# One-hots of four tiles in one comparison, weights turned block by block, and transfers moved around the message stage

### What is the reference?

```python
def sage_conv(x, src, dst, Wl, bl, Wr):
    summed = segment_sum(x[src], dst); cnt = segment_sum(ones, dst)
    mean = summed / maximum(cnt, 1.0)[:, None]
    return mean @ Wl.T + bl + x @ Wr.T

h = relu(layernorm(x))
h = relu(sage_conv(h, src, dst, Wl0, bl0, Wr0))
h = relu(sage_conv(h, src, dst, Wl1, bl1, Wr1))
x = x + h
h = relu(layernorm(x))
m = relu(concat([h[src], edge_attr]) @ W1.T + b1) @ W2.T + b2
agg = segment_sum(m, dst)
gi, gh = agg @ W_ih.T + b_ih, h @ W_hh.T + b_hh        # parts r, z, n
r, z = sigmoid(i_r + h_r), sigmoid(i_z + h_z)
n = tanh(i_n + r * h_n)
h_new = (1 - z) * n + z * h
out = x + h + gamma * (h_new - run_mean) * rsqrt(run_var + 1e-5) + beta
```

### Which lines change?

One-hots: the numbers 1..128 and 1..320 are laid out once for four tiles (448 halves each); each tile's place and key are written out as marks, two copies for every 64 numbers; one comparison of 128 x 1,792 fp16 elements makes the one-hots of four tiles, in two, later three buffers. Raw weights: loaded, transposed and stored in blocks of 128 columns (five buffers in, six out) instead of whole; ih_n and ih_z are no longer turned ahead, but loaded raw into the staging buffer and transposed at the r and n gates. x + h2 is stored node tile by node tile as it is made, before it waited for gate biases and for hh_r; the gate biases are loaded after the edges and summed by GpSimd. The r gate waits for the low parts of 512 nodes at a time.

```diff
+TB = 4
+NB = -(-FULL // TB)
+ROWS = (P + NT * AW) // 64
+PLACE_ROWS = P // 64
+HOT_BUF = [b % 2 if b < 6 else (b - 4) % 3 for b in range(NB)]
+RI = 5
+RO = 6
-TURNED = ["Wl1", "Wr1", "W1a", "W2", "hh_r", "ih_r", "ih_n", "hh_n", "ih_z", "hh_z"]
+TURNED = ["Wl1", "Wr1", "W1a", "W2", "hh_r", "ih_r", "hh_n", "hh_z"]
-RAW_TILES = [15, 18, 21, 24, 26, 28, 32, 34, 36, 38, 40, 42, 44, 46]
-RAW_TILES += [48 + 11 * c + k for c in range(9) for k in (2, 5, 8)]
+RAW_TILES = [13, 16, 19, 21, 24, 26, 28, 32, 34, 38, 40, 44, 46] + [50 + 5 * c for c in range(20)]
...
+            def load_raw(m):
+                if m >= RI:
+                    sp.wait_ge(S["raw_pe"], m - RI + 1)
+                w, k = (TURNED[RAW[m][0]], RAW[m][1]) if m < len(RAW) else ("Wr0", m - len(RAW))
+                sp.dma_start(raw[m % RI][:, :, :],
+                             weight_rows[w][:, k * P:(k + 1) * P].rearrange("(b p) k -> p b k", p=P))\
+                  .then_inc(raw_loaded[m % RI], 16)
...
-            sp.wait_ge(S["x1_made"], NT)
-            for t, a in ((br_b, b_ih[0:D]), (bz_b, b_ih[D:2 * D]), (za[0], b_hh[0:D]), (za[1], b_hh[D:2 * D])):
-                sp.dma_start(t[:, :], a.partition_broadcast(P)).then_inc(S["gate_bias"], 16)
-            stage_weights("hh_r")
-            for n in range(NT):
+            for n in range(NT):
+                if n == NT // 2:
+                    stage_weights("hh_r")
                 sp.wait_ge(S["xh_made"], n + 1)
                 sp.dma_start(xh_stash[:, n, :], xt[:, n, :]).then_inc(S["xh_stored"], 16)
...
             stage_weights("ih_r")
-
+            for j in range(2):
+                sp.wait_ge(p_stored[j], 16 * (NT // 2))
+            for t, a in ((br_b, b_ih[0:D]), (bz_b, b_ih[D:2 * D]), (va[0], b_hh[0:D]), (va[1], b_hh[D:2 * D])):
+                sp.dma_start(t[:, :], a.partition_broadcast(P)).then_inc(S["gate_bias"], 16)
...
+            def make_marks(a, b):
+                dve.tensor_copy(marks[:, a:b, 0:2 * PLACE_ROWS],
+                                places[:, a:b].unsqueeze(2).to_broadcast([P, b - a, 2 * PLACE_ROWS]))
+                link(dve.tensor_copy(marks[:, a:b, 2 * PLACE_ROWS:2 * ROWS],
+                                     keysA[:, a:b].unsqueeze(2).to_broadcast([P, b - a, 2 * (ROWS - PLACE_ROWS)])))
...
-            def tile_hots(t):
-                if t >= RB:
-                    dve.wait_ge(S["hot_used"], t - RB + 1)
-                dve.tensor_scalar(hot_b[t % RB][:, :], iota16[:, 0:P], placeF[:, t:t + 1], None, ALU.is_equal)
-                dve.tensor_scalar(hot_k[t % RB][:, :], iota16[:, :], keyA[:, t:t + 1], None, ALU.is_equal)\
-                   .then_inc(S["hot_ready"], 1)
+            def one_hots_of(b):
+                if HOT_FREE[b]:
+                    dve.wait_ge(S["hot_used"], HOT_FREE[b])
+                mark = marks[:, TB * b:TB * (b + 1), :].rearrange("p t (r e) -> p (t r) e", e=2).unsqueeze(2)
+                dve.tensor_tensor(hots[HOT_BUF[b]][:, :].rearrange("p (r i e) -> p r i e", i=32, e=2),
+                                  numbers[:, :, :].rearrange("p t (r i e) -> p (t r) i e", i=32, e=2),
+                                  mark.to_broadcast([P, TB * ROWS, 32, 2]), ALU.is_equal).then_inc(S["hot_ready"], 1)
...
             pe.wait_ge(S["split_lo"], END_RAW["ih_r"])
-            pe.wait_ge(S["agg_f"], 3 * KC)
-            pe.wait_ge(S["agg_lo"], 3 * KC)
             for n in range(NT):
                 if n >= 2:
                     r_state(n)
+
+                if n % KC == 0:
+                    pe.wait_ge(S["agg_lo"], KC * (n // KC + 1))
+                if n < KC:
+                    job("ih_n", n)
                 product(bank[n % 2], nodes(RT, n), weights("ih_r"), start=False).then_inc(S["r_done"], 1)
...
                 product(bank[4 + n % 2], nodes(hT, n), weights("hh_n")).then_inc(S["n_done"], 1)
+                if n < KC:
+                    job("ih_z", n)
```

More of the change, by code:

```diff
@@ L51 @@
 TRIPLE_OF = [range(GA * g, min(GA * (g + 1), FULL)) for g in range(NA)]
-RB = 8
+TB = 4
[3 more added lines that the diff above has]
+HOT_BUF = [b % 2 if b < 6 else (b - 4) % 3 for b in range(NB)]
+HOT_FREE = [max([TB * (c + 1) for c in range(b) if HOT_BUF[c] == HOT_BUF[b]], default=0) for b in range(NB)]
+SOON = 24
+RI = 5
+RO = 6
 GENERAL_AT = 20
@@ L68 @@
 JOBS += [("h2", n) for n in range(NT)]
+LN_CHUNKS = [(0, NT), (0, NT - 2), (NT - 2, NT)]
+JOBS += [("ih_n", k) for k in range(KC)]
+JOBS += [("ih_z", k) for k in range(KC)]
 JOB = {name: i for i, name in enumerate(JOBS)}
-LN_CHUNKS = [(0, NT), (0, NT - 2), (NT - 2, NT)]
-TURNED = ["Wl1", "Wr1", "W1a", "W2", "hh_r", "ih_r", "ih_n", "hh_n", "ih_z", "hh_z"]
+TURNED = ["Wl1", "Wr1", "W1a", "W2", "hh_r", "ih_r", "hh_n", "hh_z"]
+LATER = ["Wl1", "Wr1", "W1a", "W2", "hh_r", "ih_r", "ih_n", "hh_n", "ih_z", "hh_z"]
 BLOCKS = {w: KC for w in TURNED}
@@ L91 @@
 ADD_LAG = 2 * GA + 1
-STORED = [16 * (i // 2 + 1 + (i % 2 == 0 and i >= 2)) for i in range(len(TURNED))]
+LO_LAG = 5
 SLOT = {"Wl0": "A", "Wr0": "B", "Wl1": "A", "Wr1": "B", "W1a": "A", "W1b": "E", "W2": "B", "hh_r": "A",
@@ L155, in build_gnn @@
         W1b_lo = misc("W1b_lo", [P, D], f32r)
-        ring = Part(w1b_at, 4 * KB)
-        hot_b = [ring(f"hot_b{j}", [P, P], f16) for j in range(RB // 2)]
-        hot_k = [ring(f"hot_k{j}", [P, NT * AW], f16) for j in range(RB // 2)]
+        hots = [Part(w1b_at, 4 * KB)("hots0", [P, TB * ROWS * 64], f16)]
         W1b_done = Part(w1b_at, 4 * KB)
@@ L178, in build_gnn @@
         leaving = Part(slots.at + 16 * KB, 16 * KB)
-        outgoing = [leaving(f"outgoing{j}", [P, KC, D], f32) for j in range(2)]
+        outgoing = [leaving(f"outgoing{j}", [P, D], f32) for j in range(RO)]
         slot = {s: (slots(f"slot{s}_hi", [P, KC, D], f32r), slots(f"slot{s}_lo", [P, KC, D], f32r))
@@ L185, in build_gnn @@
         stage = stage_part("stage", [P, KC + 1, D], f32)
-        raw0 = Part(stage_at, 10 * KB)("raw0", [P, KC, D + ED], f32)
+        raw_part = Part(stage_at, 10 * KB)
+        raw = [raw_part(f"raw{j}", [P, KC, P], f32) for j in range(RI)]
         asum = [stage[:, KC, j * P:(j + 1) * P] for j in range(2)]
@@ L199, in build_gnn @@
         first_raw = early("first_raw", [P, KC, D], f32)
-        turned_w1b = early("turned_w1b", [P, D], f32)
         rows = Part(feat_at, 40 * KB)
@@ L260, in build_gnn @@
         va = [tmps(f"va{j}", [P, D], f32) for j in range(2)]
-        ring2 = Part(tmp_at, 4 * KB)
-        hot_b += [ring2(f"hot_b{j}", [P, P], f16) for j in range(RB // 2, RB)]
-        hot_k += [ring2(f"hot_k{j}", [P, NT * AW], f16) for j in range(RB // 2, RB)]
+        hots.append(Part(tmp_at, 4 * KB)("hots1", [P, TB * ROWS * 64], f16))
         ht_at = tmps.at
@@ L268, in build_gnn @@
         keyed = Part(za_at, 4 * KB)
-        iota16 = keyed("iota16", [P, NT * AW], f16)
+        hots.append(Part(za_at, 4 * KB)("hots2", [P, TB * ROWS * 64], f16))
         placeF = keyed("placeF", [P, TC], f32)
         keyF = keyed("keyF", [P, TC], f32)
-        keyA = keyed("keyA", [P, NA * GA], f32)
         from_w = keyed("from_w", [P, NWA], f32)
@@ L283, in build_gnn @@
         bias_at = bias.at
-        raw = [raw0, Part(bias_at, 10 * KB)("raw1", [P, KC, D + ED], f32)]
+        one_hots = Part(bias_at, 10 * KB)
+        numbers = one_hots("numbers", [P, TB, ROWS * 64], f16)
+        marks = one_hots("marks", [P, NB * TB, 2 * ROWS], f16)
+        places = one_hots("places", [P, NB * TB], f16)
+        keysA = one_hots("keysA", [P, NB * TB], f16)
         bl0_b = bias("bl0_b", [P, D], f32)
@@ L303, in build_gnn @@
             tab_ready tab2_ready hot_ready hot_used a_added one_ready one_used one_step one_added one_all
-            asum_made cnt_done cnt_out wl0_loaded wr0_loaded raw_pe raw_out split_hi split_lo ln_stats ln_sqrt ln_ready
+            asum_made cnt_done cnt_out wl0_loaded raw_pe raw_out split_hi split_lo ln_stats ln_sqrt ln_ready
             h_made staged tr_pe tr_hi tr_lo u_done u_out sv_done z_made g_made x1_made
@@ L309, in build_gnn @@
             r_done r_sum r_made n_done n_hn n_mul n_bias n_sum n_made z_done z_sum z_gate z_diff z_mul z_new z_scaled
-            z_base z_out dve_chain pool_chain gate_bias n_bias_loaded""".split()
+            z_base z_out dve_chain pool_chain gate_bias gate_sums n_bias_loaded""".split()
         S = {n: ctx.enter_context(nc.semaphore("s_" + n)) for n in names}
@@ L315, in build_gnn @@
         p_gathered = [ctx.enter_context(nc.semaphore(f"s_p_gathered{j}")) for j in range(GB)]
-        raw_loaded = [ctx.enter_context(nc.semaphore(f"s_raw_loaded{j}")) for j in range(2)]
-        raw_stored = [ctx.enter_context(nc.semaphore(f"s_raw_stored{j}")) for j in range(2)]
+        raw_loaded = [ctx.enter_context(nc.semaphore(f"s_raw_loaded{j}")) for j in range(RI)]
+        raw_stored = [ctx.enter_context(nc.semaphore(f"s_raw_stored{j}")) for j in range(RO)]
         x_again = [ctx.enter_context(nc.semaphore(f"s_x_again{j}")) for j in range(2)]
```

(135 more changed lines are left out.)

### What does the profiler show before the change?

One profiled execution on the slowest core, in us unless ns is written; L12 is line 12 of the kernel. 1 busy time (PEld: TensorE's weight loads), 2 busy tenths in 40 slices (PEclk: granted clock), 3 DMA queues, 4 the chain that ended last, 5 costly groups with the idle time before them and its releaser, 6 DMA issues.

```text
span 794.8 us, 10433 instructions
## 1 busy us (share of the span) xinstructions
PE 735.4 (93%) x3461; PEld 585.0 (74%) x3461; DVE 576.7 (73%) x1064; ACT 354.1 (45%) x669; POOL 222.2 (28%) x222
## 2 busy tenths in 40 slices
PE   4579997999999998978999999999999899999996
PEld 2356664888888887866777777777768688788785
DVE  6789998575643445777999999999974451433898
ACT  8684331111231001526888888888862330212110
POOL 1000000000000001437777777777500000355232
PEclk9899998999999999998999999999999899999999
DMA  7177875010011120787888878888802010110343
GB/s 248 50 233 231 281 247 161 1 54 1 1 67 41 40 94 17 231 305 235 256 260 262 261 240 257 253 242 245 268 2 88 20 53 1 54 53 27 96 146 126
DMA packets 58950, 114.19 MB, mean 144 GB/s; under 512 B 5812, under 2 KB 27560, under 8 KB 56334
## 3 DMA queue, kind: packets, MB, share of 16 engines
q1 hardware_dynamic: 39838, 59.32, 23.4%
q0 software_dynamic: 13360, 43.79, 17.7%
q10 hardware_dynamic: 5696, 10.37, 3.7%
HBM read 92.28 MB, written 21.17 MB: 143 GB/s over the span
## 4 chain that ended last, share of the span: by engine, by line
PE 60%; issue 11%; DVE 7%; DMA 3%; POOL 1%; ACT 1%; POOLq 0%; SPq 0%; DVEq 0%; ACTq 0%
PE ps L1323 22%; PE ps L1462 5%; PE ps L1475 5%; PE ps L1476 5%; PE ps L1464 5%; PE ps L1463 5%; PE ps L1545 3%; PE ps L1417 3%; PE ps L1416 3%; PE ps L1451 2%; DMA p_table<-va 2%; DMA te<-h_stash 1%; PE ps L1484 1%; DVE tb L1260 1%; PE ps L1305 1%
## 5 line engine op out<-in xcount | busy, mean ns | idle before, releaser
L484 POOL DMA_INDIRECT gathered<-p_table,srcI x167 | 158.0, 946 | 65.6 <-issue 48.5
L471 POOL TENSOR_TENSOR xt<-x,h 128x512 f32<-128x512 f32 x10 | 13.3, 1338 | 327.9 <-ACT h L634 327.9
L1061 DVE TENSOR_TENSOR ps<-ps,gathered 128x1024 f32<-128x1024 f32 x84 | 101.9, 1213 | 3.9 <-DMA gathered<-p_table,srcI 3.9
L1069 DVE SCALAR_TENSOR_TENSOR m_lo<-ps,m_hi 128x1024 fp32r<-128x1024 f32 x84 | 100.6, 1198 | 0.0
L654 ACT ACTIVATE m_hi<-ps 128x1024 fp32r<-128x1024 f32 x84 | 85.4, 1017 | 10.1 <-DVE ps L1061 8.8
L1416 PE MATMUL ps<-u_hi,AT 128*128 128x512 f32 x200 | 77.9, 389 | 0.0
L1417 PE MATMUL ps<-u_lo,AT 128*128 128x512 f32 x200 | 77.8, 389 | 0.0
L1462 PE MATMUL ps<-W1b_hi,eaT_hi 128*128 128x512 f32 x167 | 73.6, 441 | 2.7 <-DVE m_lo L1069 2.0
L1475 PE MATMUL ps<-m_hi,hot 128*128 128x512 f32 x167 | 66.0, 395 | 0.8 <-DVE m_lo L1069 0.8
L1464 PE MATMUL ps<-W1b_hi,eaT_lo 128*128 128x512 f32 x167 | 66.5, 398 | 0.0
L1463 PE MATMUL ps<-W1b_lo,eaT_hi 128*128 128x512 f32 x167 | 66.4, 398 | 0.0
(11 more groups left out here) (254 smaller groups left out, 1629.4 us busy)
## 6 DMA issues: line engine op xcount, KB each, us to landing
ea<-in_edge_attr SPq DMA_DIRECT2D x41, 256.0 KB, 4.4
turned<-outgoing SPq DMA_DIRECT2D x10, 1024.0 KB, 8.7
stage<-turned SPq DMA_DIRECT2D x9, 1024.0 KB, 4.9
raw<-in_L_gnn_W_hh SPq DMA_DIRECT2D x3, 1024.0 KB, 6.4
raw<-in_L_gnn_W_ih SPq DMA_DIRECT2D x3, 1024.0 KB, 6.8
gathered<-p_table,srcI POOLq DMA_INDIRECT x167, 4.2
h_stash<-h ACTq DMA_DIRECT2D x10, 256.0 KB, 4.5
p_table<-va ACTq DMA_DIRECT2D x10, 256.0 KB, 3.3
```

The source lines that it names most:

```text
L484: pool.indirect_dma_start(out=gathered[b][:, j * D:(j + 1) * D], out_offset=None, in_=p_table[:, :], in_offset=bass.IndirectOffsetOnAxis(a ...
L1061: dve.tensor_tensor(psQ[n % QB][:, 0:k], psQ[n % QB][:, 0:k], gathered[n % GB][:, 0:k], ALU.add)\
L1069: dve.scalar_tensor_tensor(m_lo[n % MB][:, 0:w], psQ[n % QB][:, 0:w], 0.0, m_hi[n % MB][:, 0:w].bitcast(f32), ALU.max, ALU.subtract).then_ ...
```

### How fast was the old version?

| | |
|---|---|
| time, median of 3 runs | 796.76 us (796.56 to 797.15) |
| profiled execution, its time | 796.74 us |
| its span | 794.8 us |
| TensorE (PE) busy | 735.4 us, 93% |
| VectorE (DVE) busy | 576.7 us, 73% |
| ScalarE (ACT) busy | 354.1 us, 45% |
| GpSimd (POOL) busy | 222.2 us, 28% |
| granted TensorE clock, mean | 0.98 |

### Did it help?

Faster: a run takes 2.3% less time than it did.

The kernel with the change took 778.34 us (median of 4 runs, 777.88 to 780.72) against 796.95 us before (796.56 to 799.47): a ratio of 0.9766, with an interval of 0.9737 to 0.9795. That is 18.6 us less. The profiled execution took 777.95 us, its span is 776.1 us.

The account below looks back on a forecast made before the run. The prediction took VectorE, busy 96.10 of 105 us, to bound counting. It summed 15 + 5 + 5 - 3.5 = 21.5 us less, about 775 us, range 762 to 793.

Parts of the forecast that it names:

- 15 us from counting: Counting stage, 28 to 133 us: cheaper one-hots save 18 us of VectorE time, counted as 15 us after partial loss.
- 5 from the start of the messages: Before the messages: late biases and spread-out stores remove a 7.02 us store and 2.13 us VectorE wait, counted as 5 us.
- 5 from the r gate: R gate: waiting per 512 nodes saves about 5 us; TensorE waited 3.5 us, next matmuls took 489 ns against 389.
- 3.5 for transposes that move to the gates: Gates: eight raw transposes of 0.44 us come back on a busy TensorE, costing 3.5 us.
- VectorE's price of the one-hots: Counting: one comparison of 1,792 elements costs 1.05 us instead of 1.48 per four tiles, 0.43 less for each of 42 blocks.
- half the speed of the slope: Counting: comparison estimated at 1.05 us; the old one-hots' slope, 0.05 us per 192 elements, would give about 0.6.
- to its own work and to the start of the stage: Counting: part of the 18 us VectorE gain is lost to these, so 15 us is counted.
- The rival: Counting: comparison runs one element at a time, about 2.0 us a block, kernel ends near 812 us; slower given 0.16.

### Why was the prediction right, and where its terms were off?

The prediction was 775 us, with 762 to 793; 778.3 were measured. It summed four terms: 15 us from counting, 5 from the start of the messages, 5 from the r gate, less 3.5 for transposes that move to the gates.

**The main cause is VectorE's price of the one-hots, 12.8 of the 18.6 us, and it was sized well.** The prediction said that VectorE bounds counting, that four tiles' one-hots cost it 1.48 us, and estimated 1.05 for the new comparison. 1.08 was recorded. That the size came out was in part luck: the rows bounded it by 0.6 and 2.2 us only, "half the speed of the slope" had no row behind it, and with another reading pattern of the same values it was 2.02 (below). VectorE's time in the stage fell by 17.7 us, where 18 had been forecast, and counting ends 15.7 us earlier, where 15 had been. With the old one-hots put back alone the kernel took 791.2 us: 12.8 of the 18.6 us go, 11.3 of them in counting itself. Another 4.4 us of counting come from the rest of the change in that stage (blocks of raw weights, fewer transposes, low parts later), which no run took apart. VectorE is busy as long there as in the kernel before, 94.3 us against 94.9, but stands still 2.8 us instead of 6.8. So the 15 us that were counted for the stage came as 11.3 from the one-hots and 4.4 from work around them; of the latter the prediction had named only the transposes.

**What limits the gain is TensorE, which the prediction only touched.** It saw TensorE busy 85 of 105 us in the kernel before, and wrote only that part of the gain is lost "to its own work and to the start of the stage". After the change TensorE is busy 44.95 of 45 us in the middle of counting. With 3.5 us of transposes added there the kernel took 782.9 us, 4.5 more, and its counting ended 3.9 us later, 0.4 of which arose before the added work. So the eight transposes that were taken away there were worth their full time once VectorE had become cheaper.

**The rival was real, and a reading pattern decided against it.** The strongest way to a slower kernel was a comparison at one element at a time, 2.0 us a block and 812 us in all. With each mark read 64 times from one element, and not as a pair 32 times, the comparison took 2.02 us and the kernel 812.7 us. The pair gives the operand an innermost run of two neighbouring elements. The Trainium skill, "Vector Engine (DVE) Microarchitecture Reference", section 5.1 on performance modes, states that a two-source operation handles two elements at a time if all operands have two-byte types, a step of one (or minus one) and more than one element in the innermost dimension, and that one element read 16 times by such an operation was handled one at a time. The two durations here agree (the mark is read 64 times): 1,082 and 2,022 ns for the same 1,792 elements. "VectorE: DVE Perf Modes" of the Trainium skill, in its section on the fixed extra latency of SBUF-source operations, has (N + 151) / 0.96 ns for the float32 add of two tensors of N elements; carried over to this fp16 comparison, as an estimate, that gives 2,024 ns for 1,792 steps and 1,091 for 896, and the measurements lie within 1% of both.

**The 5 us at the start of the messages did not come: this is the step that failed.** The prediction took a 7.02 us store and a 2.13 us wait of VectorE in the chain of waits for time that could be saved. The transfers did get faster: the stores of x + h2 land in 3.1 us instead of 8.1, those of the table in 2.5 instead of 3.3. But TensorE works through that stretch: from its first product with W1a to the last sum of the table it was busy 26.74 of 26.90 us before and 26.46 of 26.50 after. Its products with W1a (2.74 us each) and the transposes between them (0.44) follow one another all the way; the chain of the kernel before had gone by the buffer's store and VectorE beside them. The lead of the kernel with the change over the kernel before, read at the same piece of work in both traces, is 15.4 us ahead of the stretch, 15.8 at the last store of the table and 15.7 at the last gather. With the old order of biases and stores put back the kernel took 780.6 us, and the stretch to the first gather was longer by 0.5 us.

**The r gate was undersized: 5 us forecast, 6.1 measured.** From the last product with W2 to the first sum of the r gate it was 9.3 us before and is 3.6 after, though a block of transposes of 0.44 us came in. The prediction had the 3.5 us of waiting, which leaves 1.5 for the lower clock; the row that it named for that, a mean of 489 ns, holds products at either clock. The 12 products right after the wait, at a granted clock of 0.50, took 5.3 us in the kernel before, and the first 12 take 2.74 after: 2.5 us. With the wait for all low parts put back alone the kernel took 785.1 us, 6.8 more than with the change whole: 3.6 us of standing still, 2.30 for the slow products and 0.65 for four slow transposes that the kernel before did not have there.

**The transposes moved to the gates cost what was said.** The lead of the kernel with the change falls from 21.3 us at the first r sum to 20.1 at the last, which is three transposed blocks of 0.44 us (the first is in the 21.3), and to 18.3 at the end of the n gate, four more: 3.5 us in all. There is a new wait of 1.6 us there, for the raw ih_z to arrive in the staging buffer, and an old one of 1.7 us, for the sums of the n gate, is gone.

The forecast, then, was nearer in its sum than in its parts: 15.7 for 15, 0.5 at most for 5 (as far as two single traces show it), 6.1 for 5, and 3.5 for 3.5. The lead is 15.6 us when W2 ends; the r and n gates add 2.7 to it (5.7 at the first r sum, less 3.0 for the seven blocks transposed after it) and the z gate 0.4, which makes the 18.7 us of the two spans.

### What carries over to other kernels?

Where a value is repeated along a two-operand VectorE operation on two-byte data, write it down twice and read it as a pair: here that is 1.08 us against 2.02, and the difference between a kernel faster by 2.3% and one slower by 2%. A store or a wait in the chain of waits is no gain to be had while the engine that paces the stretch works on beside it (here TensorE, 26.74 of 26.90 us), so ask for that engine's busy time there before pricing it. Where TensorE stands still, price the work after it too: here a wait of 3.6 us made the kernel 6.8 us longer.

### What did the runs show that was not expected?

The duration that is recorded for a short instruction is not its price. With the one-hots put back tile by tile, the two comparisons have means of 327 and 377 ns from 60 to 120 us, in the kernel before 244 and 294; yet both kernels made about the same number in those 60 us, 104 and 102 tiles, with VectorE busy nearly all the time:

```profile
L930 DVE TENSOR_SCALAR hots<-numbers,keyA 128x320 f16<-128x320 f16 x104 | 38.6, 377 | 0.0
L929 DVE TENSOR_SCALAR hots<-numbers,placeF 128x128 f16<-128x128 f16 x104 | 34.0, 327 | 0.0
```

These two lines alone add up to 72.6 us in a stretch of 60: the recorded spans overlap.

The granted clock in the early stage differs from one execution to the next with the same work: from 20 to 40 and from 40 to 60 us it was 0.91 and 1.00 in the profile of the change, 0.83 and 0.91 in that of the kernel with its gate biases loaded early again, whose counting ended 1.5 us later. A difference of that size between two single profiles is no finding.
